# New orders on ScalarE, VectorE and GpSimd within a pair of an attention and modulation kernel

## The diff under test

ScalarE: twelve exps of batch 0 instead of eight go ahead of the first a^T part, the last four between the two parts; the high k goes between the eighth and the ninth exp of batch 1, and the two high parts of y follow all exps. VectorE: the second residual and the low k go ahead of the reciprocal of batch 1's sums. GpSimd: both scalings of y go ahead of batch 1's normalizing, where the second stood behind its first piece.

```diff
--- before.py
+++ after.py
@@ -321,10 +321,10 @@
                     ysc[:, q.batch() + b, :].unsqueeze(2).to_broadcast([P, NC, P]),
                     ALU.mult).then_inc(yx_done, 1)
 
-            def normalize(p, b, chunks):
+            def normalize(p, b):
 
                 pool.wait_ge(rz_done, p.count(2, b + 1))
-                for c in chunks:
+                for c in range(NC):
                     heads = slice(HC * c, HC * c + HC)
                     s = S[b][:, heads, 0:P]
                     nc.gpsimd.tensor_tensor(s, s, rz[:, b, heads].unsqueeze(2).to_broadcast([P, HC, P]),
@@ -350,13 +350,11 @@
                         nc.gpsimd.affine_select(out=s, in_=s, compare_op=ALU.is_ge, fill=mask_out, base=0,
                                                 pattern=[[0, 8], [-1, P]], channel_multiplier=1)\
                             .then_inc(sel_done, 1)
-                normalize(p, 0, range(NC))
+                normalize(p, 0)
                 if back:
                     scale_y(p.at(-1), 0)
-                normalize(p, 1, range(0, 1))
-                if back:
                     scale_y(p.at(-1), 1)
-                normalize(p, 1, range(1, NC))
+                normalize(p, 1)
                 add_bias(p)
 
             run_pairs(step)
@@ -459,19 +457,18 @@
                     scores = att[:, :, 0:2 * KPAD].rearrange("p j (c k) -> p j c k", c=2)
                     nc.scalar.activation(S[n // 2][:, heads, :].rearrange("p (c j) k -> p j c k", c=2),
                                          scores[:, :, :, 0:KEYS], ACT.Copy, scale=QSCALE).then_inc(s_kept, 1)
-                exps(p, 0, range(0, 8))
+                exps(p, 0, range(0, 12))
                 if back:
                     keep_aT_hi(p.at(-1), 0)
-                exps(p, 0, range(8, 12))
+                exps(p, 0, range(12, H))
                 if back:
                     keep_aT_hi(p.at(-1), 1)
-                exps(p, 0, range(12, H))
-                exps(p, 1, range(H))
+                exps(p, 1, range(0, 8))
+                if ahead:
+                    keep_k_hi(p.at(1))
+                exps(p, 1, range(8, H))
                 if back:
                     keep_yx_hi(p.at(-1), 0)
-                if ahead:
-                    keep_k_hi(p.at(1))
-                if back:
                     keep_yx_hi(p.at(-1), 1)
                 if not back:
                     act.wait_ge(dn_step, 1)
@@ -648,11 +645,11 @@
                 if back:
                     first_residual(p.at(-1), 0)
                 transpose_blocks(p, 0)
+                if back:
+                    first_residual(p.at(-1), 1)
+                if ahead:
+                    keep_k_lo(p.at(1))
                 invert_sum(p, 1)
-                if back:
-                    first_residual(p.at(-1), 1)
-                if ahead:
-                    keep_k_lo(p.at(1))
                 if back:
                     keep_yx_lo(p.at(-1), 0)
                     keep_yx_lo(p.at(-1), 1)
```

More of the change, by code:

```diff
@@ L650, in step @@
                 transpose_blocks(p, 0)
-                invert_sum(p, 1)
                 if back:
@@ L655, in step @@
                     keep_k_lo(p.at(1))
+                invert_sum(p, 1)
                 if back:
```

## What the kernel has to compute

```python
qkv = x @ c_attn_w + c_attn_b
k = concatenate([k_img, k_word], axis=1)        # v likewise
scores = where(kj <= qi + 1, q @ k.T / sqrt(32), -10000) + mask
x = x + softmax(scores) @ v @ c_proj_w + c_proj_b
w = scale * weight[:, :, :, 0] * cond[:, None, :]
w = w * rsqrt(sum(w * w, axis=2) + 1e-8)
x = x + einsum('boi,bil->bol', w, x.reshape(b, 512, 128)).reshape(b, 128, 512)
```

## Where the time went without the edit

| | before |
|---|---|
| profiled execution | 2460.52 us, span 2458.7 us |
| TensorE matmuls busy | 2274.4 us (93%) |
| VectorE busy | 1831.8 us (75%) |
| ScalarE busy | 1552.7 us (63%) |
| GpSimd busy | 1150.0 us (47%) |
| granted TensorE clock, mean | 0.99 |
| block transpose (L558), mean | 2311 ns |
| one piece of normalizing (L330), mean | 1160 ns |

### Profiler output for the unedited kernel

The page is one execution under the profiler, slowest core; times in us unless marked ns, Lnnn a source line. Parts: engine busy times, 40 slices in busy tenths (PEclk is TensorE's granted clock), DMA queues, the critical chain, the costliest instruction groups (busy, mean ns, idle before and its releaser), DMA issues.

```text
span 2458.7 us, 60978 instructions
## 1 busy us (share of the span) xinstructions
PE 2274.4 (93%) x22688; PEld 2006.5 (82%) x22688; DVE 1831.8 (75%) x6545; ACT 1552.7 (63%) x5668; POOL 1150.0 (47%) x969
## 2 busy tenths in 40 slices
PE   7799999999999999999999999999999999999996
PEld 6688888888888888888888888888888888888885
DVE  3687787787787787777777777777777777777774
ACT  4656656656656656656657657657657667667563
POOL 0355455455455455455455455455455454454452
PEclk9899999999999999999999999999999999999998
DMA  5365565565665665565665665665665665665653
GB/s 180 114 194 164 170 193 162 172 194 159 174 193 157 177 189 157 181 190 153 185 184 155 188 180 157 191 183 153 192 176 158 193 177 156 194 173 160 193 161 108
DMA packets 168730, 423.67 MB, mean 172 GB/s; under 512 B 17776, under 2 KB 34160, under 8 KB 152048
## 3 DMA queue, kind: packets, MB, share of 16 engines
q1 hardware_dynamic: 168432, 419.76, 57.7%
HBM read 251.67 MB, written 168.03 MB: 171 GB/s over the span
## 4 chain that ended last, share of the span: by engine, by line
PE 51%; ACT 35%; DVE 11%; issue 1%; DMA 1%; POOL 1%; SPq 0%; POOLq 0%; DVEq 0%
ACT S L398 24%; PE B L724 16%; PE att L754 9%; PE A L686 8%; PE A L687 7%; PE A L688 7%; ACT aT_hi L486 6%; DVE yx_lo L500 5%; DVE k_lo L510 4%; ACT k_hi L388 4%; PE att L765 3%; ACT yx_hi L405 1%; DVE k_lo L513 0%; DMA S<-in_L_cond_c_attn_w 0%; POOL S L330 0%
## 5 line engine op out<-in xcount | busy, mean ns | idle before, releaser
L330 POOL TENSOR_TENSOR S<-S,rz 128x512 f32<-128x512 f32 x512 | 580.6, 1160 | 665.1 <-DVE rz L551 665.1
L398 ACT ACTIVATE S<-S,nmax 128x129 f32<-128x129 f32 x2048 | 794.7, 413 | 2.2 <-DVE nmax L547 2.1
L460 ACT ACTIVATE S<-att 128x1032 f32<-128x1032 f32 x256 | 266.1, 1040 | 688.2 <-PE att L754 688.2
L540 DVE CUSTOM_DVE_ANT_0 S<-S,maskb 128x129 f32<-128x129 f32 x2048 | 618.7, 367 | 78.6 <-POOL S L350 78.0
L350 POOL TENSOR_SCALAR_AFFINE_SELECT S<-S 128x1024 f32<-128x1024 f32 x256 | 291.7, 1139 | 609.9 <-ACT S L460 609.8
L558 DVE STREAM_TRANSPOSE pB<-S 128x2048 f32<-128x2048 f32 x128 | 295.8, 2311 | 202.9 <-POOL S L330 202.8
L398 ACT ACTIVATION_READ_ACCUMULATOR S<-S,nmax 128x1 f32 x2048 | 431.5, 211 | 0.0
L686 PE MATMUL A<-yx_hi,l_hi 128*128 128x256 f32 x1024 | 295.0, 288 | 110.0 <-DVE yx_lo L500 110.0
L686 PE MATMUL B<-xT_hi,w_hi 128*128 128x256 f32 x1024 | 294.9, 288 | 27.8 <-DVE xb L565 27.8
L686 PE MATMUL A<-xT_hi,w_hi 128*128 128x256 f32 x1024 | 295.9, 289 | 7.9 <-DVE w_lo L500 7.9
L686 PEld LDWEIGHTS A<-yx_hi,l_hi 128*128 128x128 f32 x1024 | 194.4, 190 | 121.7 <-issue 111.7
(11 more groups left out here) (95 smaller groups left out, 5462.0 us busy)
## 6 DMA issues: line engine op xcount, KB each, us to landing
p_blocks<-pB SPq DMA_DIRECT2D x512, 256.0 KB, 4.2
pT<-p_blocks SPq DMA_DIRECT2D x128, 1024.0 KB, 5.7
xT<-in_xt SPq DMA_DIRECT2D x64, 512.0 KB, 4.8
xin<-in_x SPq DMA_DIRECT2D x64, 512.0 KB, 5.4
vrow<-v_rows SPq DMA_DIRECT2D x64, 512.0 KB, 3.9
out<-xb SPq DMA_DIRECT2D x64, 512.0 KB, 8.6
maskb<-in_mask_Bx1x1xS_ff SPq DMA_DIRECT2D x64, 128.0 KB, 8.4
S<-in_L_cond_c_attn_w SPq DMA_DIRECT2D x2, 768.0 KB, 8.3
```

What stands on the lines that cost most here:

```text
L330: nc.gpsimd.tensor_tensor(s, s, rz[:, b, heads].unsqueeze(2).to_broadcast([P, HC, P]), ALU.mult).then_inc(norm_done, 1)
L398: last = nc.scalar.activation(S[b][:, h, :], S[b][:, h, :], ACT.Exp, bias=nmax[:, b, h:h + 1], accum_out=zsum[:, b, h:h + 1])
L460: nc.scalar.activation(S[n // 2][:, heads, :].rearrange("p (c j) k -> p j c k", c=2), scores[:, :, :, 0:KEYS], ACT.Copy, scale=QSCALE).the ...
L540: last = nc.vector.tensor_tensor_reduce(out=S[b][:, h, :], in0=S[b][:, h, :], in1=maskb[:, p.slot, b, :], scale=1.0, scalar=LOWEST, op0=AL ...
```

## Expected

TensorE was taken as the bound, except for two waits on VectorE's order (1.6 and 0.5 us a pair of 36.98). A net gain of 0.33 us over 62 pairs, about 20 us, gave 2440 us, range 2408 to 2456.

## On the chip

Change in run time: +2.4%.

The changed kernel took 2518.51 us (median of 4 runs, 2517.55 to 2520.01) beside 2460.68 us for the kernel before: a ratio of 1.0236, 95% interval 1.0218 to 1.0253. It is 58 us slower, where about 20 us less had been forecast. A pair in the middle takes 37.84 us instead of 36.98.

What follows compares the result with a forecast made beforehand.

Steps and rivals of the forecast that it cites:

- the low part of y: VectorE's low y, 2.12 us, was to end about 1.25 us earlier, near 1200.0; alone about 1.2 us a pair.
- all four pieces of batch 1's normalizing: On GpSimd, behind the second reciprocal (about 1197.7 instead of 1195.84): expected in about 5.0 us, to 1203.0; undisturbed 4.04 us.
- its way to a slower kernel: Batch 1's normalizing stretches another 0.6 us, scores begin 0.25 us later than now: about 2476 us; slower given 0.08.
- the scores wait for the low part of q: On TensorE, the next scores wait for VectorE's low q and begin near 1206.9 instead of 1207.25.
- the last one: Final step: scores beginning earlier gain about 0.33 us a pair, and 62 pairs give about 20 us.
- the wait for the second residual: TensorE's wait in q's projection, about 0.5 us, was to end with the second residual ahead of the second reciprocal.
- The prediction's sum: About 1.2 us a pair from the earlier low y, cut by later normalizing, transpose and low q to about 0.33 us.

## Review

### Why the prediction was wrong

The main cause is a collision that the change sets up: VectorE's low part of the next x (the low x) runs into GpSimd's first masking of the scores at the start of each step, and the exps begin 10.52 us behind the scores instead of 9.13. With the low x moved ahead of the demodulation, the changed kernel took 2428.42 us instead of 2518.51; the same move in the kernel before left it at 2461.89 us (2460.75 without). Each row below is read from a pair in the middle of the trace, from the first score product to the first exp and on to the next scores; the last column is an estimate, 2460.7 us plus 62 times the change of the pair.

| kernel | scores to exps, us | exps to next scores, us | pair, us | measured, us | by 62 pairs, us |
|---|---|---|---|---|---|
| before | 9.13 | 27.85 | 36.98 | 2460.7 | |
| changed | 10.52 | 27.32 | 37.84 | 2518.5 | 2514 |
| changed, low x ahead of the demodulation | 9.13 | 27.30 | 36.43 | 2428.4 | 2427 |
| changed, VectorE's order put back | 10.46 | 27.07 | 37.54 | 2497.5 | 2495 |
| before, ScalarE's new order alone | 10.46 | 26.58 | 37.04 | 2465.2 | 2464 |
| the same, low x ahead | 9.13 | 26.57 | 35.70 | 2381.8 | 2381 |
| before, low x ahead | 9.13 | 27.84 | 36.97 | 2461.9 | 2460 |

**Right: the stretch that the change reorders, from the first exp to the next scores.** The prediction had the low part of y about 1.25 us earlier; counted from the first exp it ended 1.36 us earlier (20.48 us instead of 21.84). It had all four pieces of batch 1's normalizing behind a later reciprocal, taking about 5.0 us beside the low y; they took 4.80, so its way to a slower kernel, this normalizing stretched by another 0.6 us, was not what happened. It had the scores wait for the low part of q and begin 0.33 us earlier than before; from exps to scores the stretch became 0.53 us shorter. With the collision removed, the kernel gained 32 us (1.3%), where about 20 had been forecast.

**Wrong: the stretch that it doesn't touch.** The step that failed is the last one, scores earlier by 0.33 us and so a pair shorter by 0.33 us: it took it for granted that the exps still begin 9.13 us behind the scores, and gave no term to what VectorE does between the low q and the row maxima. There the list is fixed: low q, demodulation (the modulated product scaled and added to x, 2.15 us), low x (1.22 us), row maxima of the masked scores, and their negated value, which each exp needs. The first masking comes about 2.05 us behind the scores. While the scores began 1.2 us behind the low q, the demodulation's second half waited for TensorE and the low x ended at about the time when the masking began. When the scores begin 0.06 to 0.22 us behind the low q, the low x begins about 1.8 to 1.9 us behind the scores, just ahead of the masking, which is held until the low x has ended: in the changed kernel it took 2.04 us, where undisturbed it took 1.09. The row maxima began 0.78 us later, and so the negated maximum, 0.18 us by itself, fell on the fourth masking and took 0.94. Together the exps were 1.39 us later, 0.86 us more than the 0.53 us gained.

**Why the wait for the second residual grew.** The prediction had it go. It was 1.0 us a pair instead of 0.5. Counted from the first exp the second residual did begin 0.54 us earlier (16.03 us instead of 16.57), but the exps themselves came 1.39 us later behind the scores, while TensorE's list came only about 0.3 us later (the first residual, which waits for TensorE, began 20.73 us behind the scores instead of 20.39). With the collision removed the wait was gone.

**What the three orders are worth.** ScalarE's order alone shortens the reordered stretch by 1.27 us; with VectorE's and GpSimd's orders only 0.53 us is left. By the table, GpSimd's order takes 0.49 us of it (27.07 us with VectorE's order put back, 26.58 with ScalarE's alone) and VectorE's 0.25 us. The normalizing of batch 1 begins 18.57 us behind the first exp with all three orders and 16.41 us with ScalarE's alone, and the transpose and the low q stand behind it. The prediction's sum held this loss, so it is no part of the miss, and it is smaller: without the collision ScalarE's order alone took 2381.8 us and all three together 2428.4, a difference of 47 us; the collision cost 90 us.

**The lock.** In these rows the operation that began first ran at its own pace, and the other waited: the low x kept 1.22 us and the masking grew; at the pair's fourth masking the order was the other way round: it took 1.17 us and the negated maximum grew by 0.76. In all four kernels in which the first masking met the low x (before, changed, VectorE's order put back, ScalarE's order alone), the masking ended 0.95 or 0.96 us behind the end of the low x, whether it had begun 0.13 us or 0.91 us behind the start of it. The demodulation, with one operand in PSUM, ran through a masking in 2.15 us and the masking in 1.09, in the changed kernel with the low x moved. The Trainium skill, page "SBUF — State Buffer", section "Who interferes with whom", says this: VectorE and GpSimd share a port pair as an exclusive lock for a whole instruction, which a VectorE operation with two SBUF inputs takes against a GpSimd operation that reads SBUF, and one with at most one SBUF input doesn't, outside the two-port modes. The trace agrees: the masking took 2.04 us beside the low x, and 1.09 us beside the demodulation. The negated maximum has one SBUF operand and was held all the same; no run shows in which mode it ran.

### What to carry to other kernels

In a software pipeline the stretch that a change leaves alone has to be costed again too: slack on one engine (here 1.2 us between the low q and the scores) may be what keeps two other engines apart. When a reorder takes such slack, list for each engine what will now run at the same time, above all VectorE operations with two SBUF operands against GpSimd operations, and put those with a PSUM operand in the overlap, as the demodulation was here. When an order that should gain shows nothing, as ScalarE's did (1.002), compare each stretch of the pair before dropping it; one exchange of two operations made it 0.968.

### What the runs showed that was not expected

- A tiny operation can pay for most of an instruction of another engine: the negated maximum (128x16) took 0.94 us behind the masking, 0.18 us without it, and being on the path it delayed the 32 exps of its pair.
- A blocked GpSimd operation shows its wait as busy time, not as idle time: GpSimd's busy time rose by 55 us with the same 969 instructions. The sign of it on the page of the profile is a mean that grows (L350, 1139 to 1395 ns).
